# Two-layer interaction tower on eight cores: step 0's operand copied by dimension, step 1's y0 made earlier in its part, and two waits between gathers

## The edit

Three edits. (1) The first 4 dimensions of all fields are copied to a new tile `by_dim`, where a dimension's fields lie next to each other, followed by the first 15 again for the wrap; seven small VectorE copies do it (19 looked-up fields, the wrap, then one per group of gathers), and step 0's products read `by_dim`. The two copies that doubled 19 fields at the end of `rows` (416 columns on ScalarE, 192 on VectorE) are dropped. (2) In step 0, part e=3, `high_y0` for step 1 stands after bank 0 instead of bank 3, and `low_y0` and `add_0` after bank 1 instead of bank 4. (3) GpSimd waits for the second lookup batch before its ninth gather and for the third before its twelfth.

```diff
@@
 LOOKUPS = DOUBLED - F
+WRAPPED = SHIFTS * (U0 - 1) - 1
+BY_DIM = F + WRAPPED + 1
@@
+LOOKED_BEFORE = {8: 2, 11: 3}
@@
 Y0_AT, HIGH_Y0_AT = (3, 4), (3, 3)
+FIRST_Y0_AT, FIRST_HIGH_Y0_AT = (3, 1), (3, 0)
@@
-        rows = sb("rows", [P, DOUBLED * D])
+        rows = sb("rows", [P, F * D])
+        by_dim = sb("by_dim", [P, DC, BY_DIM])
@@ first_factors
-            x = rows[:, 0:1]
+            x = by_dim[:, e, 0:1]
             part, n, h = list(x.ap[0]), last - first + 1, rows_of_slice(first).stop // SHIFTS
-            return (bass.AP(x.tensor, x.offset + e, [part, [0, n], [D, h], [0, SHIFTS]]),
-                    bass.AP(x.tensor, x.offset + e + SHIFTS * first * D, [part, [SHIFTS * D, n], [D, h], [D, SHIFTS]]))
+            return (bass.AP(x.tensor, x.offset, [part, [0, n], [1, h], [0, SHIFTS]]),
+                    bass.AP(x.tensor, x.offset + SHIFTS * first, [part, [SHIFTS, n], [1, h], [1, SHIFTS]]))
@@ gpsimd
             for f in range(LOOKUPS, F):
+                if f - LOOKUPS in LOOKED_BEFORE:
+                    pool.wait_ge(look_filled, LOOKED_BEFORE[f - LOOKUPS])
                 gather(f)
@@ scalar
-            act.wait_ge(rows_picked, len(PICKS) - 1)
-            nc.scalar.activation(rows[:, F * D:F * D + by_act], rows[:, 0:by_act], ACT.Copy).then_inc(doubled_by_act, 1)
@@
-                            if (e, k) == HIGH_Y0_AT:
+                            if (e, k) == (HIGH_Y0_AT if q else FIRST_HIGH_Y0_AT):
                                 high_y0(q + 1)
@@ vector
+            def keep_dims(to, first, end):
+
+                x = rows[:, first * D:end * D].rearrange("p (f d) -> p d f", d=D)[:, 0:DC, :]
+                nc.vector.tensor_copy(by_dim[:, :, to:to + end - first], x).then_inc(dims_made, 1)
@@
             dve.wait_ge(rows_picked, len(PICKS))
-            nc.vector.tensor_copy(rows[:, F * D + by_act:DOUBLED * D], rows[:, by_act:LOOKUPS * D]).then_inc(rows_doubled, 1)
-
-            dve.wait_ge(rows_doubled, 1)
-            dve.wait_ge(doubled_by_act, 1)
+            keep_dims(0, 0, LOOKUPS)
+            keep_dims(F, 0, WRAPPED)
             for k, end in enumerate(GATHER_ENDS):
-                dve.wait_ge(gathered[k], NDMA * (end - (GATHER_ENDS[k - 1] if k else LOOKUPS)))
+                first = GATHER_ENDS[k - 1] if k else LOOKUPS
+                dve.wait_ge(gathered[k], NDMA * (end - first))
+                keep_dims(first, first, end)
+            dve.wait_ge(dims_made, 2 + len(GATHER_ENDS))
             full_product(0, 0, 1)
             full_product(0, 2, 3)
             half_product()
@@
-                            if (e, k) == Y0_AT:
+                            if (e, k) == (Y0_AT if q else FIRST_Y0_AT):
                                 dve.wait_ge(yh_made, q + 2)
                                 low_y0(q + 1, slice(0, COLS), yl_made)
                                 add_0(q + 1)
```

More of the change, by code:

```diff
@@ L246, in build @@
         gathered = [sem(f"gathered{k}") for k in range(len(GATHER_ENDS))]
-        rows_doubled = sem("rows_doubled")
-        doubled_by_act = sem("doubled_by_act")
+        dims_made = sem("dims_made")
         table_loaded = [sem(f"table_loaded{k}") for k in range(len(LOOK_LOADS))]
@@ L338, in first_factors @@
         def first_factors(e, first, last):
-            x = rows[:, 0:1]
+            x = by_dim[:, e, 0:1]
             part, n, h = list(x.ap[0]), last - first + 1, rows_of_slice(first).stop // SHIFTS
-            return (bass.AP(x.tensor, x.offset + e, [part, [0, n], [D, h], [0, SHIFTS]]),
-                    bass.AP(x.tensor, x.offset + e + SHIFTS * first * D, [part, [SHIFTS * D, n], [D, h], [D, SHIFTS]]))
+            return (bass.AP(x.tensor, x.offset, [part, [0, n], [1, h], [0, SHIFTS]]),
+                    bass.AP(x.tensor, x.offset + SHIFTS * first, [part, [SHIFTS, n], [1, h], [1, SHIFTS]]))
         def half_factors():
-            x = rows[:, 0:1]
+            x = by_dim[:, 1, 0:1]
             part = list(x.ap[0])
-            return (bass.AP(x.tensor, x.offset + 1, [part, [1, DC - 1], [D, HALF], [0, SHIFTS]]),
-                    bass.AP(x.tensor, x.offset + 1 + HALF * D, [part, [1, DC - 1], [D, HALF], [D, SHIFTS]]))
+            return (bass.AP(x.tensor, x.offset, [part, [BY_DIM, DC - 1], [1, HALF], [0, SHIFTS]]),
+                    bass.AP(x.tensor, x.offset + HALF, [part, [BY_DIM, DC - 1], [1, HALF], [1, SHIFTS]]))
         FULL_MADE = (2, 4, 5, 6)
         HALF_MADE = (3, 7)
-        by_act = batch[PICKS[-1][0]][0] * D
         def rest_copied_by(j):
```

## The program it belongs to

```python
e = jnp.stack([tbl_f[ids[:, f]] for f in range(32)], axis=1)   # 1024 x 32 fields x 32 dims
x0, prev, outs = e, e, []
for W in (filter_0, filter_1):
    z = jnp.einsum('bhd,bmd->bhmd', x0, prev)
    b, h, m, d = z.shape
    z = z.reshape(b, h * m, d)
    cur = jax.nn.relu(jnp.einsum('bpd,pn->bnd', z, W[0]))      # 128 outputs each
    prev = cur
    outs.append(cur)
z = jnp.sum(jnp.concatenate(outs, axis=1), axis=-1)
h = jnp.concatenate([z, dense_ctx], axis=1)
h = jnp.maximum(h @ W_top1 + b_top1, 0.0)
h = jnp.maximum(h @ W_top2 + b_top2, 0.0)
y = h @ W_top3
```

## Baseline

| what | value |
|---|---|
| median of 3 runs | 256.28 us (255.63 to 256.7) |
| profiled execution, device time | 255.22 us |
| its span, slowest core | 253.3 us |
| spans of cores 0 to 7 | 251.6, 253.3, 251.5, 253.3, 250.8, 249.2, 248.7, 250.9 us |
| busy on the slowest core | PE 239.4 us (94%), DVE 215.9 (85%), POOL 213.7 (84%), ACT 180.6 (71%) |
| chain that ended last | PE 76%, DVE 15%, issue 6%, ACT 2% |

### One profiled run, no edit

One profiled execution on the slowest core, in us unless ns is written; L12 is line 12 of the kernel. 1 busy time (PEld: TensorE's weight loads), 2 busy tenths in 40 slices (PEclk: granted clock), 3 DMA queues, 4 the chain that ended last, 5 costly groups with the idle time before them and its releaser, 6 DMA issues.

```text
span 253.3 us, 3738 instructions; the slowest of 8 cores (248.7 to 253.3 us)
## 1 busy us (share of the span) xinstructions
PE 239.4 (94%) x1064; PEld 185.7 (73%) x1064; DVE 215.9 (85%) x455; ACT 180.6 (71%) x619; POOL 213.7 (84%) x138
## 2 busy tenths in 40 slices
PE   7746989999899999999999999999999999999895
PEld 3736665867688678868886788678867886788794
DVE  7425694999999999997999799979997999799962
ACT  3603275984699669976997699769975997699512
POOL 6786293897479979999999999999999999999930
PEclk9995999999999999999999999999999999999999
DMA  6995029957000188009900800090000000000000
GB/s 134 284 319 212 1 88 282 263 179 237 0 1 0 35 218 311 21 3 237 309 35 2 247 3 0 0 247 3 4 0 0 0 5 0 0 0 1 3 0 0
DMA packets 9062, 23.33 MB, mean 92 GB/s; under 512 B 1473, under 2 KB 1730, under 8 KB 8658
## 3 DMA queue, kind: packets, MB, share of 16 engines
q1 hardware_dynamic: 8624, 22.89, 30.5%
q0 software_dynamic: 416, 0.21, 0.5%
q10 hardware_dynamic: 2, 0.00, 0.0%
HBM read 22.29 MB, written 0.80 MB: 91 GB/s over the span
## 4 chain that ended last, share of the span: by engine, by line
PE 76%; DVE 15%; issue 6%; ACT 2%; POOL 0%; POOLq 0%; DVEq 0%; ACTq 0%
PE ps_a L1070 29%; PE ps_d L1070 22%; PE ps L1012 8%; DVE parts L744 5%; DVE y L756 4%; PE ps L1159 3%; PE ps_a L1105 2%; PE ps_d L1105 2%; PE ps_a L1076 1%; PE ps L1037 1%; DVE parts L734 1%; PE ps L1076 1%; DVE xs L762 1%; ACT pools L589 1%; DVE z L800 1%
## 5 line engine op out<-in xcount | busy, mean ns | idle before, releaser
L580 ACT ACTIVATE pools<-ps_a,rows 128x128 f32<-128x128 f32 x564 | 154.5, 398 | 18.9 <-PE ps_a L1070 17.6
L744 DVE SCALAR_TENSOR_TENSOR parts<-ps_d,rows,parts 128x128 f32<-128x128 f32 x304 | 82.6, 342 | 11.8 <-PE ps_d L1070 9.6
L473 POOL TENSOR_TENSOR paired_sum<-pools 128x1024 f32<-128x1024 f32 x31 | 74.8, 2412 | 12.5 <-ACT pools L580 12.0
L756 DVE TENSOR_REDUCE y<-parts 128x128 f32<-128x1024 f32 x31 | 62.0, 1999 | 0.0
L1070 PE MATMUL ps_a<-wh,yh 128*128 128x512 f32 x141 | 54.9, 390 | 0.0
L1070 PE MATMUL ps_a<-wl,yh 128*128 128x512 f32 x141 | 52.5, 391 | 1.2 <-DVE yl L817 0.8
L1070 PE MATMUL ps_a<-wh,yl 128*128 128x512 f32 x141 | 52.5, 391 | 0.0
L1070 PE MATMUL ps_d<-wh,yl 128*128 128x512 f32 x107 | 42.0, 392 | 0.0
L1070 PE MATMUL ps_d<-wl,yh 128*128 128x512 f32 x107 | 41.8, 390 | 0.0
L1070 PE MATMUL ps_d<-wh,yh 128*128 128x512 f32 x107 | 41.7, 390 | 0.0
L1070 PEld LDWEIGHTS ps_a<-wl,yh 128*128 128x128 f32 x141 | 26.5, 188 | 7.4 <-DVE yl L817 1.3
(11 more groups left out here) (123 smaller groups left out, 241.3 us busy)
## 6 DMA issues: line engine op xcount, KB each, us to landing
xs<-x_dram SPq DMA_DIRECT2D x35, 256.0 KB, 5.0
w_plain<-in_filter SPq DMA_DIRECT2D x1, 2048.0 KB, 13.3
looked<-x_last SPq DMA_DIRECT2D x1, 2048.0 KB, 14.4
xp<-x_dram SPq DMA_DIRECT2D x7, 256.0 KB, 3.3
parts<-in_filter SPq DMA_DIRECT2D x1, 1024.0 KB
parts<-in_filter SPq DMA_DIRECT2D x2, 512.0 KB
w<-in_w_top SPq DMA_DIRECT2D x2, 512.0 KB, 6.3
looked<-in_small_tables SPq DMA_DIRECT2D x1, 960.0 KB
```

What stands on the lines that cost most here:

```text
L473: nc.gpsimd.tensor_tensor(paired_sum[:, :, :], pools[:, e % 2, 0:n, :], pools[:, e % 2, n:2 * n, :], ALU.add).then_inc(paired, 1)
L580: ins = nc.scalar.activation(pools[:, e % 2, HB * a + i, :], ps_a[number % A_RING][:, i * N:(i + 1) * N], ACT.Copy, scale=rows[:, x:x + 1])
L744: ins = nc.vector.scalar_tensor_tensor(out=parts[:, e, i, :], in0=bank[:, i * N:(i + 1) * N], scalar=rows[:, x:x + 1], in1=parts[:, e, i, ...
L756: nc.vector.tensor_reduce(y1[:, e, :], parts[:, e, 0:PART_UNITS, :].rearrange("p u n -> p n u"), AX.X, ALU.add).then_inc(reduced, 1)
```

## Forecast, written ahead of the run

The prediction took the slowest core's head as bound by the lookups, then the start of step 1. Head +0.4 us, earlier y0 gaining 0.15 to 0.3 and waits nothing summed to +0.1 to +0.3: 256.3 us, range 254.4 to 257.5.

## Measured

Faster: a run takes 0.71% less time than it did.

| | before | after |
|---|---|---|
| median | 256.29 us (16 runs, 255.57 to 256.7) | 254.51 us (16 runs; 14 of them 253.39 to 255.72) |
| ratio, 95% interval | | 0.9929 (0.9912 to 0.9946) |
| spans of cores 0 to 7, profiled execution, us | 251.6, 253.3, 251.5, 253.3, 250.8, 249.2, 248.7, 250.9 | 250.3, 251.5, 250.3, 252.7, 251.1, 253.6, 249.6, 251.3 |

The change made the kernel 0.7% faster, about 1.8 us.

What follows compares the result with a forecast made beforehand.

Steps and rivals of the forecast that it cites:

- nothing waits: GpSimd's two waits between gathers: lookup batches two and three end before the ninth and twelfth gathers start, so no effect.
- the way out: Gathers held back leave the lookups unstalled on the slow cores: about 253 us; faster by over 0.5% had chance 0.22.
- The copies by dimension: Head, before step 0's products: seven small copies, about 0.8 us, replace a 0.30 us copy and wait; head +0.4 us net.
- the shorter reads: Step 0's first products: reading without the stride saves hardly anything, 0.1 us.
- the earlier y0: End of step 0: TensorE's 0.85 us wait for yl goes, VectorE's banks hold step 1's second bank; gain 0.15 to 0.3 us.

## Afterwards

### Why the prediction missed

The prediction was no change, 256.3 us. The kernel became faster, 254.51 us, inside the range of 254.4 to 257.5 but on the side that had a chance of only 0.22.

**The main cause of the gain is the pair of waits between GpSimd's gathers.** Put alone into the kernel before, they gave 253.33 us against 256.26 (ratio 0.9906, interval 0.987 to 0.9941). The whole change without them took 255.84 us (0.9973, interval 0.9945 to 1.0001). Over all executions of these runs, the slower die was 2.8 us behind in the kernel before and 2.7 without the waits, and level with the other with the waits alone. While GpSimd issues gathers back to back, one each 1.21 us, the cores of one die show TensorE creeping through the table lookups and its signals arriving 4 to 10 us late. With every gather held back until after the lookups, all eight cores ran them without a stall, beside DMA engines that the filter's loads kept 94 to 99% busy, and VectorE started its third and last pick of looked-up rows at 17.3 to 18.6 us. With the gathers in their place and the filter's loads delayed, four cores still started it at 25.3 to 28.1 us, with the DMA engines only 11 to 25% busy during much of the stall. So it is the gathers, and not the filter's loads or full DMA engines. Whether it is their issue by GpSimd or their own small transfers, no run separates. A pause of some 2 us ahead of the ninth gather lets the lookups pass: the slowest third pick moved from 27.2 to 22.4 us on the changed kernel and to 23.0 us with the waits alone.

**The step that failed: "nothing waits".** The prediction compared the end of TensorE's matmuls (the third batch at 13.42 us) with the start of the twelfth gather (16.24) and the ninth (12.60), and concluded that the waits would find their counts already reached. But a wait ends when the signal arrives. In the changed kernel GpSimd idled 1.7 to 2.5 us before its ninth gather on cores 0 to 3, where TensorE had ended the second batch about 2.6 to 3.5 us before that gather, and on core 7, where the batch itself began late behind 2.32 us of waiting for its table's load. The trace of before held the warning: VectorE's first pick, which waits for the second batch alone, started at 21.81 us behind 6.47 us of idle time with a "remote" release (by an event that the profile can't place), some 10 us after that batch's matmuls. The prediction did name the way out, that gathers held back could leave the lookups unstalled, and priced it at about 253 us. That is what the waits alone measured; it was given too small a chance, because the stall was taken as it stood, without asking what caused it.

**The copies by dimension: their cost right in one case and wrong in the other, the gain of the shorter reads too small.** The seven small copies were put at about 0.8 us and the loss at the start of the products at 0.4. (The row behind it, six operations in 0.59 us, holds operations of 12 to 16 columns, not of 16 alone.) They took 0.75 us on a core whose GpSimd was idle, and TensorE's first bank of step 0 came 6.27 to 6.29 us behind the third pick instead of 5.93 to 5.95, 0.34 later. But with the waits in place the picks come earlier and the copies fall into GpSimd's work on the filter, where they took 1.84 to 3.35 us on cores 0 to 3 and 7. The prediction had read the layout of a head that the change itself moved. The Trainium skill, "SBUF — State Buffer", section "SBUF: two separate sides", says that VectorE and GpSimd share a port pair, and that a VectorE copy that uses both of its ports, or a GpSimd instruction, holds the pair from start to end while the other waits. The traces agree in direction, by 0.75 us apart and 2.73 us side by side for the same copies; that the port is the reason was not tested. The shorter reads gave more than the forecast 0.1 us: two products of 256 columns took 0.76 instead of 0.90 us, the later pair of 512 columns 2.51 instead of 2.98 to 3.01, and TensorE's wait of 0.43 us for these was gone. From the third pick to step 0's first addition to the sum of y0, the four stalled cores took 17.07 to 17.09 us before and 16.87 to 16.89 with the copies and no waits, 0.2 less. But from that addition to the end of the span the copies' kernel took 208.94 us in the mean, and the kernels with the earlier y0 and no copies 208.75, although TensorE shows the same waits in both. Why is open. So where GpSimd is idle this edit is worth about nothing, against the 0.4 us of loss that was forecast. Beside the waits it seems to cost: without it the kernel had a ratio of 0.9909 (0.9888 to 0.9929), with it 0.9929 (0.9912 to 0.9946), but these intervals overlap, so that isn't settled.

**The earlier y0: right.** The forecast was that TensorE's wait of 0.85 us for the low part of y0 goes and that a wait for a VectorE bank takes most of it back, 0.15 to 0.3 us in net. TensorE then waited 0.56 us for that bank. From the addition named above to the end of the span a core took 208.99 to 209.12 us with the waits alone, and 208.67 to 208.83 in the two runs with the waits and this edit, 0.3 us less in the mean, at the top of the forecast. With the copies by dimension beside it only 0.09 us of this is seen (208.96 to 209.11 before, 208.83 to 209.01 with both edits and no waits), by the loss told above.

**Why 5 us gained in the head are only about 2 at the end.** The time is that of the slowest of eight cores, and the four that never stalled are held up further on (cores 5 and 6 by 2.9 us of waiting for gathered rows before the first product). In the kernel before they reached the addition named above at 39.7 to 41.8 us and the stalled ones at 42.5 to 44.3; with the waits alone all eight reached it at 40.0 to 42.5. So taking the stall away could give about 2.5 us at most. On the stalled cores, part is given back before the products are through. On core 1 after the change it took 20.1 us from the third pick (22.39) to that addition (42.49), against 17.1 on core 3 before (27.20 to 44.27). The copies stretched, and TensorE idled for gathered rows and then ran at the lower clock in this very stretch. By the windows view, the two kernels in turn:

```profile
core 3: us, PE busy (x) PEld busy (x) DVE busy (x) ACT busy (x) POOL busy (x), PEclk, DMA share, GB/s
...
20.00:22.00 2.00, 0.79 (x3) 0.65 (x3) 0.19 (x1) 0.50 (x1) 0.23 (x1) 0.50 0.95 361
...
26.00:28.00 2.00, 2.00 (x12) 1.52 (x11) 0.73 (x3) 0.35 (x1) 0.03 (x1) 1.00 0.00 0
```

```profile
core 1: us, PE busy (x) PEld busy (x) DVE busy (x) ACT busy (x) POOL busy (x), PEclk, DMA share, GB/s
...
26.00:28.00 2.00, 1.42 (x4) 0.27 (x3) 1.97 (x9) 0.00 (x0) 1.05 (x3) 0.50 0.00 0
28.00:30.00 2.00, 2.00 (x11) 1.97 (x11) 1.18 (x3) 1.29 (x3) 1.84 (x2) 0.50 0.00 0
```

Before, TensorE had fallen to 1.2 GHz (0.50) during the stall but was back at 2.4 GHz (1.00) by 26 us, ahead of the products. After, it was still at 1.2 GHz while it turned and multiplied them. Core 5 of the changed kernel did not stall in its lookups and was yet the slowest at 253.6 us; it reached the addition at 44.68 us. And in that one profile cores 2 and 3 lost another 0.7 and 2.2 us behind the addition (209.76 and 211.22 us to the end, where the other six took 208.85 to 209.02): on core 3 VectorE waited 3.35 us for step 1's x from DRAM, and TensorE then 1.48 and 0.51 us for VectorE's banks. No profile of another kernel shows this, and no run separates these parts.

### What to carry to other kernels

When an engine crawls with "issue" gaps and others wait on "remote" releases, look at what GpSimd does at that time: a burst of indirect DMAs can be the cause, as here, and a wait of about 2 us between two gathers paid for itself. Judge a new wait by when the signal arrives at the engines that already wait for it, not by when the matmul that sends it ends. And when a change moves one stage earlier, cost the next stage beside its new neighbours.

### What the runs showed of the hardware

- Gathers issued back to back (one each 1.21 us) delayed TensorE and its signals by 4 to 10 us on the four cores of one die, and hardly at all on the other die. For the same kernel it was cores 0 to 3 in one profile and cores 4 to 7 in all 27 executions of two later series. Why one die, and by which path the gathers get in TensorE's way, stays open. The Trainium skill, "DMA: Bandwidth & Descriptors", section "SWDGE vs HWDGE vs iDMA", says that the descriptors of a DMA issued by GpSimd are computed by its cores and written into rings; no run here shows whether those writes are what blocks.
- DMA engines that were 94 to 99% busy with plain loads, and no gathers, did not delay the lookups on any of eight cores.
- The delay outlives the gathers: lookups or picks came free about 2 us after the eighth gather's end in the changed kernel (12.62 to 14.84 on core 1) and 3.2 us after the last one's with the filter's loads delayed (18.52 to 21.71).
- Seven VectorE copies of 4 to 76 columns took 0.75 us with GpSimd idle and 1.84 to 3.35 us beside its tensor operations.
